# Constant matmuls and one constant activation at the start of a one-core audio tower

**Profile.** How to read it: one execution, slowest core, us unless ns; L and a number is a source line. 1 busy time by engine, 2 the same in 40 slices (tenths; PEclk the granted TensorE clock), 3 DMA queues, 4 the chain that set the end, 5 groups by cost and what they waited for, 6 DMA issues and landing times.

```text
span 766.8 us, 11595 instructions
## 1 busy us (share of the span) xinstructions
PE 687.0 (90%) x4536; PEld 419.3 (55%) x4536; DVE 484.3 (63%) x1070; ACT 307.3 (40%) x442; POOL 104.4 (14%) x153
## 2 busy tenths in 40 slices
PE   4799977998899999999999999999998999964994
PEld 2357463544365566565664567656654576542663
DVE  0985649649967488677468846883968565135631
ACT  1332310561364625434357722336157543615140
POOL 3014230200006015000040021300040000020000
PEclk9999998899999999999999999999999999977995
DMA  5400272027040000631320002017200120010001
GB/s 155 122 0 1 59 176 69 19 75 182 2 123 1 1 1 4 170 73 36 89 62 2 1 1 47 17 42 202 62 2 3 31 62 3 2 31 0 2 1 30
DMA packets 30243, 37.56 MB, mean 49 GB/s; under 512 B 4877, under 2 KB 29657, under 8 KB 30062
## 3 DMA queue, kind: packets, MB, share of 16 engines
q1 hardware_dynamic: 30190, 36.83, 18.7%
HBM read 20.48 MB, written 16.34 MB: 48 GB/s over the span
## 4 chain that ended last, share of the span: by engine, by line
PE 71%; DVE 16%; ACT 7%; issue 3%; POOL 1%; DMA 1%; DVEq 0%; ACTq 0%
PE acc L711 14%; PE ps L619 11%; PE ps L696 6%; PE ps L639 6%; PE ps L652 5%; DVE m L1150 5%; PE ps L674 4%; PE ps L643 3%; PE ps L656 3%; PE ps L630 3%; DVE m L1146 3%; PE ps L666 3%; PE ps L699 2%; PE ps L692 2%; PE ps L605 2%
## 5 line engine op out<-in xcount | busy, mean ns | idle before, releaser
L900 ACT ACTIVATE pt<-ps 125x750 f32<-125x750 f32 (+4 forms) x168 | 103.8, 657 | 161.2 <-PE ps L693 71.1
L674 PE MATMUL ps<-ks,qs 96*128 96x500 bf16 (+3 forms) x384 | 88.3, 318 | 14.6 <-DVE m L1146 5.2
L696 PE MATMUL ps<-qs,ks 98*128 98x250 bf16 (+3 forms) x384 | 88.5, 310 | 6.8 <-DVE m L1150 1.7
L619 PE MATMUL ps<-cv,W 128*128 128x375 f32 x288 | 92.7, 480 | 0.0
L1146 DVE TENSOR_REDUCE m<-ps 125x1 f32<-125x625 f32 (+1 forms) x96 | 78.4, 865 | 21.9 <-PE ps L676 21.7
L1150 DVE TENSOR_REDUCE m<-ps 125x4 f32<-125x500 f32 (+2 forms) x72 | 70.2, 1021 | 13.0 <-PE ps L676 12.5
L699 PE MATMUL ps<-mask_k,idb 125*128 125x125 bf16 x360 | 74.7, 223 | 0.0
L904 ACT ACTIVATE pt<-ps 125x1000 f32<-125x1000 f32 (+1 forms) x72 | 60.0, 867 | 35.4 <-PE ps L699 35.3
L619 PEld LDWEIGHTS ps<-cv,W 128*128 128x128 f32 x288 | 53.8, 189 | 36.5 <-issue 2.2
L711 PE MATMUL acc<-pt,vaug 125*32 125x250 f32 (+3 forms) x960 | 67.6, 395 | 0.9 <-ACT pt L904 0.7
L711 PE MATMUL acc<-pt,v 125*65 125x250 f32 (+3 forms) x240 | 64.3, 386 | 0.4 <-ACT pt L900 0.2
(11 more groups left out here) (183 smaller groups left out, 1123.2 us busy)
## 6 DMA issues: line engine op xcount, KB each, us to landing
stackd<-parts SPq DMA_DIRECT2D x16, 281.2 KB, 3.8
qs<-stackd SPq DMA_DIRECT2D x8, 562.5 KB, 4.8
ks<-stackd SPq DMA_DIRECT2D x8, 562.5 KB, 6.5
stackd<-parts SPq DMA_DIRECT2D x8, 421.9 KB, 3.6
stackd<-parts SPq DMA_DIRECT2D x16, 140.6 KB, 3.7
qs<-stackd SPq DMA_DIRECT2D x8, 281.2 KB, 3.6
ks<-stackd SPq DMA_DIRECT2D x8, 281.2 KB, 5.0
out_dram<-xin SPq DMA_DIRECT2D x4, 468.8 KB
```

The source lines that it names most:

```text
L619: mm = nc.tensor.matmul(d[0:m, C1 + s:C1 + s + HALF], w[k], src[k][:, s:s + HALF], start=(k == 0), stop=(k == n - 1))
L674: nc.tensor.matmul(d[0:WL, c + s:c + e], qs[0:STACK, SLOT[g], h + k, P * i:P * i + WL], ks[0:STACK, SLOT[g], h + k, s:e], start=True, stop ...
L696: mm = nc.tensor.matmul(d[0:WL, c + s:c + e], ks[:, SLOT[g], h + k, P * i:P * i + WL], qs[:, SLOT[g], h + k, s:e], start=True, stop=not diag)
L900: ins = nc.scalar.activation(pt[:, i % 2, h, a0:T], ring(b, key)[0:P, C0 + a0:C0 + T], ACT.Exp, scale=HD ** -0.5 if st == "F" else DH ** -0.5)
```

**Old kernel.**

| what | value |
|---|---|
| median of 3 runs | 772.33 us (771.04 to 772.95) |
| profiled execution: own time | 768.74 us |
| profiled execution: span | 766.8 us |
| busy share PE, DVE, ACT, POOL | 90%, 63%, 40%, 14% |
| mean granted TensorE clock | 0.960 |
| granted clock in 8 to 24, 24 to 30, 30 to 40, 40 to 80 us | 1.00, 0.93, 0.87, 1.00 |
| TensorE idle before its first instruction | 9.36 us |
| TensorE idle ahead of the second sequence's projection | 4.30 us, ending at 28.7 us |
| first gate projection matmul (L619) | starts at 37.25 us |
| DMA traffic of the opening | falls from 101 to 8 GB/s at about 33.8 us |
| table loads of ScalarE in the whole kernel | 1 |
| Chain of waits, shares of the span | PE 71%, DVE 16%, ACT 7% |

**Computes.**

```python
def tok(x, W_in, conv_w, conv_b, W_x, W_z, W_out, gamma, beta):
    xe = einsum('bld,ed->ble', x, W_in)                    # 192 -> 384
    h  = silu(depthwise_conv(xe, conv_w, taps=4) + conv_b)
    xg = silu(einsum('ble,fe->blf', h, W_x))
    zg = silu(einsum('ble,fe->blf', h, W_z))
    y  = einsum('blf,df->bld', xg * zg, W_out)
    return gamma * (y - mean(y)) / (std(y) + 1e-6) + beta

h = tok(x, ...)
h = h + attention(layernorm(h), heads=12, causal=True)
h = h + gated_experts(layernorm(h), experts=3, top_k=2)    # causal softmax attention in each expert
return h
```

**Modification.** TensorE waits for two counts of `consts` instead of one (the first stands for `idf`, the second for `idb`) and then does 56 matmuls of the bf16 identity with itself, 128x128 each, into the buffer `acc`. ScalarE waits for `idf` and does one Tanh of one column of it into the tile `rl`, before it waits for `w_in`. Nothing reads either result: the first product into `acc` starts its sum anew, and `rl` is written before it is read.

```diff
+WARM = 56
@@ TensorE, before its first unit of work
-            pe.wait_ge(consts, 1)
+            pe.wait_ge(consts, 2)
+            for n in range(WARM):
+                nc.tensor.matmul(acc[:, 0:128], idb[:, :], idb[:, :], start=True, stop=True)
             run()
@@ ScalarE, before its first unit of work
+            act.wait_ge(consts, 1)
+            nc.scalar.activation(rl[:, 0, 0:1], idf[0:P, 0:1], ACT.Tanh)
             act.wait_ge(w_in, W_IN)
             run()
```

**Estimate beforehand.** The prediction took one opening chain from input to VectorE's convolution as the bound. Taking off 1.28 us (table load) and 2.03 us (projection) sums to 3.3 us, not all sure to reach the end: 769.2 us, range 766.8 to 771.6 us.

**Outcome.** Change in run time: -0.33%.

| | before | after |
|---|---|---|
| median of 14 runs | 772.20 us (769.02 to 774.68) | 770.31 us (766.9 to 771.5) |
| profiled execution: own time | 768.74 us | 770.61 us |
| profiled execution: span | 766.8 us | 768.5 us |
| mean granted TensorE clock | 0.960 | 0.951 |
| VectorE's first convolution tap | 18.81 us | 14.78 us |

The ratio is 0.9967 with a 95% interval of 0.9953 to 0.9981: 2.5 us faster (1.5 to 3.6 us). The profiled execution of the changed kernel is 1.9 us longer than that of the kernel before, though the medians go the other way, so the two spans can't be subtracted: executions of one kernel differ by up to 5.7 us here (769.02 to 774.68 us).

The account below looks back on a forecast made before the run.

Parts of the forecast that it names:

- The table load leaves the chain: Between first transposes and ScalarE's first copy: the load moves ahead of the input, copy from 12.23 to about 10.95 us, 1.28 us gained.
- faster transposes add nothing: At ScalarE's first copy: it also waits for column constants landing about 10.7 us, so faster transposes add nothing to 1.28 us.
- The first projection at the fast pace: First projection on TensorE: started at its fast pace after the constant matmuls, 4.46 us becomes 2.43 us, 2.03 us gained.
- The two pauses ahead of the projection: TensorE between constant work and first projection: pauses of about 1.7 and 2 us may make it slow again, leaving 1.3 us.
- Less than the sum of 3.3 us reaches the end: At the first gate projection: from 37.25 to about 34.0 us, where large weights have only just landed; not all need carry.
- A shift at 37 us carries to the end: From 37 us on TensorE is nearly always busy, so a shift there carries to the end.
- Another table without Exp: Tanh first on ScalarE loads a table without Exp; ten reloads of 1.28 us, about 782 us; chance of slower 0.05.
- The total: Whole kernel: 769.2 us, range 766.8 to 771.6 us; chance of faster 0.64, within 0.3% 0.31.

**Why the prediction was right, and where steps of it missed.**

The main cause: the constant work brings VectorE's first convolution tap forward by 4.03 us, from 18.81 to 14.78 us, but TensorE reaches the gate projection only 1.25 us earlier, at 36.00 instead of 37.25 us, because it projects the second sequence at half clock after a long pause (9.85 us, not 8.5 us: 1.36 us lost) and then stands idle until the last weights have landed (1.43 us lost). The part that is left reaches the end: in a second profiled execution of the kernel before, which met the same stretches of half clock later on as the changed kernel, the last projection starts at 753.57 us, and in the changed kernel at 752.16 us. Measured over all runs the gain is 2.5 us (1.5 to 3.6 us); the two matched executions show 1.4 us of it. The other microsecond is not explained by any trace here. It may be scatter: executions of the kernel before at one mean granted clock (0.953) differ by 2 us in span. Or the kernel before loses more in its second projection in many of its executions than in the two that were traced; no trace of it shows that, but with the constant activation alone, where the pause ahead of that projection was 4.81 us, it took 9.74 us.

Point by point:

- **The table load leaves the chain (predicted 1.28 us, copy at 10.95 us).** It ran at 0.73 us and left it. The copy out of the transposes moved by more, from 12.23 to 10.26 us, for two reasons. The forecast held that faster transposes add nothing; that missed, because 10.95 us is when the first transposes end at their slow pace (10.94 us), while the constants were in at about 10.6 us. With the activation alone the copy started at 11.10 us, its last part waited for the slow transposes until 12.28 us, and the first tap gained 0.70 us; only with fast transposes does the whole copy start when the constants land. And the constants were issued 0.36 us earlier in the profiled execution of the changed kernel and landed 5.1 us later, at the moment the copy starts. In three other kernels with both parts of the change the copy started at 10.44 to 10.74 us and the first tap at 14.97 to 15.27 us, so up to 0.5 us of the 4.03 us belongs to that execution. With the load left where it was and the matmuls kept, the copy started at 11.38 us, so the load's place was worth 1.1 us between these two kernels. In the Trainium skill, "ScalarE: Activation LUTs", section "What ACT_TABLE_LOAD costs", a load measures about 1283 ns, and each switch to another set costs a drain besides, 2.66 us in all. The trace agrees on the load (1.28 us); since the program has one load and no switch, no run here shows the drain.
- **The first projection at the fast pace (predicted 4.46 to 2.43 us).** It took 2.4 us, and with it this step and the last brought the first tap forward by 4.03 us, where their sum had been forecast as 3.3 us. The constant matmuls ended at 8.0 us, before the input came at 9.06 us. The two pauses ahead of the projection, 1.09 and 1.02 us where about 1.7 and 2 us were forecast, did no harm; 2.06 us did none either in the kernel without the constant activation. Transposes and projection ran at their fast pace from the first instruction. The granted clock reads 1.00 there in both kernels, so the pace is read from the durations. In the Trainium skill, "TensorE: Matmul & The Clock Gate", section "What's actually happening", the lower clock is the default and activity lifts it. The trace agrees: the first six transposes took 1.49 us after 9.4 us of idleness and 0.86 us after the constant matmuls.
- **Less than the sum of 3.3 us reaches the end (right in kind, mis-sized).** This is the step that missed by most. The first gate projection matmul was forecast at about 34.0 us, just behind the large weights, and came at 36.00 us. Two sizes were off. The weights were taken to be there by 34 us, from the traffic of the kernel before; in the changed kernel the traffic ran until about 35.0 us, and TensorE started 1.0 us after its end. When the gate projections waited for their own weights alone, they started at 33.35 us without a pause and the kernel took 767.92 us, 2.2 us less than the change by the ratios. And the second projection was taken to last 8.5 us as before, and lasted 9.85 us. It was forecast to be no different because the pause ahead of it stayed as long; the pause did stay (4.30 and 4.81 us), but how much of the projection then ran at half clock varied between executions: 9.85 us in the changed kernel and 8.35 us in the kernel with the separate wait. With that pause filled by 80 more constant matmuls it took 6.9 us, and together with the separate wait the kernel took 764.75 us, 7.2 us less than before by the ratio.
- **A shift at 37 us carries to the end.** It did, 1.28 us at the gates and 1.41 us at the last projection, between executions with the same stretches of half clock after 40 us.
- **Another table without Exp (the way to a slower kernel).** It did not happen: the changed kernel has one table load, as before.
- **The total.** 769.2 us was forecast and 770.31 us measured, 3.1 us of gain against 2.5 us by the ratio. In the traces 4.03 us was gained at the first tap, where 3.3 us was forecast, and 2.8 us of it was lost by the gate projection, where the forecast time had left 0.2 us for that. The measured gain is nearer to the forecast than the 1.4 us of the matched traces, and no run shows why, so that part of the agreement was not earned by the sum and counts as luck.

Neither half of the change is clearly faster by itself: with the constant activation alone the ratio was 0.9986 (0.9967 to 1.0005), with the constant matmuls alone 0.9981 (0.9961 to 1.0001). The intervals are too wide to say how the two halves add.

**What to carry to other kernels.**

After taking time off the start of a chain, look for the next arrival that it will meet: here a semaphore shared by all later weights capped the gain, and a separate wait for the one transfer that was needed was worth nearly as much again as the change (2.2 us, about 0.4 to 4.1 us by an estimate from the two intervals). Filling a long pause of TensorE with constant work gave the work behind it its fast pace (6.9 us in place of 9.85 us), and on top of the separate wait the median fell from 767.92 to 764.75 us, though the two intervals overlap and the profiled executions had equal spans (765.6 us). Ahead of another wait (the 2.90 us that the filled pause left in front of the weights) the gain came back as a slow stretch, 28.40 us for what had taken 26.74 us, and the kernel was no faster than before (0.9992). And before subtracting two spans, compare their granted clocks stretch by stretch.

**What the runs showed of the hardware.**

- Two executions of one and the same kernel differed by 3.0 us of span (766.8 and 769.8 us) with openings equal to 0.04 us. Three of the stretches in which they differ show granted clocks of 1.00 in the first, and 0.79, 0.72 and 0.79 in the second.
- TensorE kept its fast pace over pauses of 1.0, 1.1 and 2.1 us in the opening (the four first matmuls of the projection behind them took 1.50 us), and the granted clock stayed at 1.00 after pauses of 1.4 and 1.5 us ahead of the gate projection. It was at half in the projection behind every pause of 4.3 to 4.8 us, and from about 36 us on after one of 2.9 us that had ended at 34.66 us. How much of the projection it slowed varied with pauses of 4.8 us: 8.35 us in one execution, 9.85 us in another.
- The profile can name the wrong releaser: the 1.43 us of idleness attributed to ScalarE's copy was a wait for weights that a DMA brings, and it vanished when the gate projection waited for its own weights alone.
- The same 20 transfers took SyncE 14.0 and 14.1 us to issue in the two executions of the kernel before, 14.4 us with the constant activation alone, and 15.5 and 15.2 us in two of the kernels with constant matmuls, but 14.3 to 14.5 us in three others with them. Why was not tried.
- The granted clock is 1.00 between 8 and 24 us in the kernel before, though its first four L639 matmuls took 2.84 us and the same four later 1.53 us. In the opening the durations, and not the clock column, show the pace.
